# One VectorE run of four products in the expert part: the third tile's squares together, the entering chunk's scaling behind them

## The chip, the cores and the metric

The kernel runs on one core of one Trainium2 chip. The metric is the device time of one execution in microseconds, lower is better. Engines are named as in the profile: PE is TensorE (PEld its weight loads), DVE is VectorE, ACT is ScalarE, POOL is GpSimd, SP is SyncE.

## What is computed

Eight attention and feed-forward layers on 4096 rows of 128 numbers (2 sequences of 2048), then a residual and a norm, and then a mixture of experts that ends the program. Only the second part is touched. Cut to that:

```python
h = layer_norm0(x0 + layers(x0))                      # "z", then "xt"
g = softmax(layer_norm(h, rn_g, rn_b) @ router_w.T)   # 4 experts
top2_w, top2_idx = top_k(g, 2); top2_w /= sum(top2_w) + 1e-8
hid = relu(layer_norm(einsum('bsd,edh->bseh', h, w1), ln_g, ln_b))   # E=4, H=256
expert_out = einsum('bseh,ehd->bsed', hid, w2)
out = layer_norm(sum of the two chosen experts' outputs * top2_w, on_g, on_b)
result = layer_norm0(h + out)
```

## The kernel before, in words

The 4096 rows are eight chunks of 512, each four tiles of 128 rows. The layer part ends about 830 us into the program. The expert part then works as a pipeline over chunks: one pass of `step` (line 1624 for VectorE, with a function of the same name for each engine) takes in chunk k+1 ("enters"), routes chunk k ("routes"), mixes the experts' outputs of chunk k-1 ("mixes") and finishes chunk k-2 ("ends"). `run_moe` calls it nine times, for (it, k) = (0,1), (0,2), (0,3), (0,4), (1,3), (1,4), (2,3), (2,4), (2,5). The first six both enter and route a chunk; the first of them ends none. Each engine has its instructions in an order written out by hand, and semaphores join them.

What matters around the change:

- **The norm of the experts' hidden rows.** Its variance comes from a product with a gram matrix. For tile t, TensorE's `gram` (lines 951 to 953, three matmuls) writes the PSUM bank `Oa`; VectorE's `squares` (line 1342) makes of it four products with `xt`, one for each expert, each with a sum along the row (a read of the accumulator follows each). There is one bank, so `gram` of tile t+1 waits for the four squares of tile t, and `route` (lines 936 to 938, which writes the same bank) waits for those of tile 3. TensorE's order in a step is: hidden 0, gram 0, hidden 1, turn_z, hidden 2, gram 1, hidden 3, hidden 4, gram 2, hidden 5, hidden 6, gram 3, hidden 7, route, turn_x (line 904), expert_out 0 (line 963), turn_std (line 886), expert_out 1 to 3. A `hidden` is four matmuls, lines 922 to 926.
- **The entering chunk.** VectorE's `stats_z` (lines 1274 to 1294) makes its mean and variance; POOL raises the variance to the power -1/2 (line 1764); `scale_x` then waits for that, and makes minus the mean over the deviation (line 1317) and, in three steps that wait for one another (lines 1320, 1323, 1326), a second variance, of which POOL again takes the root (line 1769). ScalarE's `normalised` (line 524, four activations that write `xt`) waits for line 1317, and turn_x for `normalised`.
- **`weave`** takes one piece of each of several sequences in turn. The four squares of tile 2 were woven with the three pieces of `scale_x`, so that the wait for POOL stands behind the first square.
- **Behind the squares** on VectorE: `gates` (lines 1378 to 1440), a chain of small operations. Line 1378 waits for `route`; line 1382 adds `router_b` to the logits, both in SBUF. `split_std` (lines 1353 to 1359) stands among them, and TensorE's turn_std waits for it.
- **POOL's long operations** in a step that ends a chunk: `add_on_b` (line 1785), between its first two powers, and `scale_and_add` (lines 1776 and 1779) behind line 1769. They are 128x512 float32 with both inputs in SBUF.

The two entries of TensorE's order that are waited for here:

```python
pe.wait_ge(square_done, (n - 1) * TE + t * EXPERTS)   # gram of tile t > 0
pe.wait_ge(square_done, n * TE)                       # route
```

Of the kernel before, what the change touches and what calls it, by code (L numbers as in the profile page):

```python
# [38 lines left out]
def build(nc, x_in, w_in, par_in, const_in, w1_in, w2_in, moe_in, row_in, bias_in, out):  # L39
    with ExitStack() as ctx:  # L40
# [246 lines left out]
        def after(engine, semaphore, n):  # L287

            if n > 0:
                engine.wait_ge(semaphore, n)  # L290
# [53 lines left out]
        def upto_chunk(it, k):  # L344
            return it * 2 + (k + 1)

        def tile(t, at=0):
            return slice(at + t * P, at + (t + 1) * P)

        def par_tile(k, t):  # L350
            return tile(t, k % 2 * CH)

        def par_tiles(k):
            return slice(k % 2 * TILES, (k % 2 + 1) * TILES)
# [745 lines left out]
        def _(dve):  # L1100
# [196 lines left out]
            def add_input(it, k):  # L1297
                n = upto_chunk(it, k)
                c = bass.ds((it * 2 + k) * CH, CH)
                dve.wait_ge(xf_done, it * 2 + k + 1)  # L1300
                if n <= 2:
                    dve.wait_ge(var_mm[0], 2 * UNITS)
                else:
                    after(dve, zt_mm, n - 2)
                dve.wait_ge(x0_loaded, 16)
                nc.vector.tensor_tensor(z[:, half(k % 2)], x[:, c], x0[:, c], ALU.add).then_inc(z_done, 1)

            def stats_z(it, k):
                dve.wait_ge(zt_mm, upto_chunk(it, k))
                yield from statistics(Z, it, k, C)  # L1310

            def scale_x(it, k):

                n = upto_chunk(it, k)
                dve.wait_ge(rstd_done[Z], n)
                dve.wait_ge(moments_step[Z], n * MOMENT_STEPS)
                nc.vector.scalar_tensor_tensor(out=minus_mean[Z], in0=mean[Z], scalar=-1.0,
                                               in1=rstd[Z], op0=ALU.mult,
                                               op1=ALU.mult).then_inc(minus_mean_done[Z], 1)
                nc.vector.tensor_tensor(x_var[:, par_tiles(k)], var[Z], rstd[Z][:, :], ALU.mult).then_inc(x_var_done, 1)  # L1320
                yield
                dve.wait_ge(x_var_done, 3 * n - 2)
                nc.vector.tensor_tensor(x_var[:, par_tiles(k)], x_var[:, par_tiles(k)], rstd[Z][:, :], ALU.mult).then_inc(x_var_done, 1)
                yield
                dve.wait_ge(x_var_done, 3 * n - 1)
                nc.vector.tensor_scalar(x_var[:, par_tiles(k)], x_var[:, par_tiles(k)], EPS_OUT, None, ALU.add).then_inc(x_var_done, 1)

            def low_x(it, k):
                n = upto_chunk(it, k)
                c = half(k % 2)  # L1330
                dve.wait_ge(xe_h_done, n)
                nc.vector.tensor_tensor(xe_l[:, c], C[:, :], xe_h[:, c].bitcast(F32), ALU.subtract).then_inc(xe_l_done, 1)

            def squares(it, k, t):

                n = upto_chunk(it, k)
                dve.wait_ge(gram_mm, (n - 1) * TILES + t + 1)
                if t == 0:
                    after(dve, hid_std_done, 2 * (n - 1))
                for e in range(EXPERTS):  # L1340
                    i = t * EXPERTS + e
                    nc.vector.scalar_tensor_tensor(out=unused[:, tile(i % 8)], in0=O[0][:, tile(e)], scalar=1.0,
                                                   in1=xt[:, par_tile(k, t)], op0=ALU.mult, op1=ALU.mult,
                                                   accum_out=hid_var[:, i:i + 1]).then_inc(square_done, 1)
                    yield

            def split_std(it, k):
                n = upto_chunk(it, k)
                parts = std_parts.rearrange("p (t j e) -> p t j e", t=TILES, j=SROWS // EXPERTS)
                std = by_tile(hid_std[:, 0:TE])  # L1350
                high = by_tile(std_h[:, :].bitcast(F32))
                dve.wait_ge(hid_std_done, 2 * n - 1)
                nc.vector.tensor_copy(std_h[:, :], hid_std[:, 0:TE]).then_inc(std_split, 1)
                dve.wait_ge(std_split, 3 * n - 2)
                if n == 1:
                    dve.wait_ge(zeros_set, 1)
                nc.vector.tensor_copy(parts[:, :, 0::8, :],
                                      high.unsqueeze(2).to_broadcast([P, TILES, 2, EXPERTS])).then_inc(std_split, 1)
                nc.vector.tensor_tensor(parts[:, :, 1, :], std, high, ALU.subtract).then_inc(std_split, 1)
# [84 lines left out]
            def mix_tile(it, k, t):  # L1444

                n = upto_chunk(it, k)
                first = ((n - 1) * TILES + t) * EXPERTS
                dve.wait_ge(expert_out_mm, (n - 1) * TILES + t + 1)
                dve.wait_ge(gate_step, n * GATE_STEPS)
                for e in range(EXPERTS):  # L1450
                    c = k % 2 * TE + t * EXPERTS + e
                    o = mix[:, par_tile(k, t)]
                    if e == 0:
                        nc.vector.tensor_scalar(o, MIXED[t % 2][:, tile(e)], gate[:, c:c + 1], None,  # L1454
                                                ALU.mult).then_inc(mix_done, 1)
                    else:
                        dve.wait_ge(mix_done, first + e)
                        nc.vector.scalar_tensor_tensor(out=o, in0=MIXED[t % 2][:, tile(e)], scalar=gate[:, c:c + 1],  # L1458
                                                       in1=o, op0=ALU.mult, op1=ALU.add).then_inc(mix_done, 1)
                    yield  # L1460

            def stats_mix(it, k):
                dve.wait_ge(mix_done, upto_chunk(it, k) * TE)
                yield from statistics(MIX, it, k, mix[:, half(k % 2)])

            def stats_sum(it, k):
                dve.wait_ge(sum_done, upto_chunk(it, k))
                yield from statistics(SUM, it, k, mix[:, half(k % 2)])

            def negate_mean(which, it, k):  # L1470
                dve.wait_ge(rstd_done[which], upto_chunk(it, k))
                dve.wait_ge(moments_step[which], upto_chunk(it, k) * MOMENT_STEPS)
                nc.vector.scalar_tensor_tensor(out=minus_mean[which], in0=mean[which], scalar=-1.0, in1=rstd[which],  # L1473
                                               op0=ALU.mult, op1=ALU.mult).then_inc(minus_mean_done[which], 1)

            def weave(*sequences):


                ended = object()
                left = list(sequences)  # L1480
                while left:
                    left = [sequence for sequence in left if next(sequence, ended) is not ended]
# [140 lines left out]
            def step(it, k, enters, routes, mixes, ends):  # L1623
                none = iter(())
                gating = gates(it, k) if routes else none
                if enters:
                    add_input(it, k + 1)
                weave(squares(it, k, 0) if routes else none, stats_mix(it, k - 2) if ends else none)
                weave(squares(it, k, 1) if routes else none, stats_z(it, k + 1) if enters else none)
                if ends:  # L1630
                    negate_mean(MIX, it, k - 2)
                weave(squares(it, k, 2) if routes else none, scale_x(it, k + 1) if enters else none)
                if routes:
                    weave(squares(it, k, 3))
                weave(itertools.islice(gating, 7))
                if routes:
                    split_std(it, k)
                if enters:
                    low_x(it, k + 1)
                weave(mix_tile(it, k - 1, 0) if mixes else none, itertools.islice(gating, 4))  # L1640
                summing = stats_sum(it, k - 2) if ends else none
                weave(mix_tile(it, k - 1, 1) if mixes else none, itertools.islice(gating, 3), summing)
                weave(mix_tile(it, k - 1, 2) if mixes else none, gating)
                weave(mix_tile(it, k - 1, 3) if mixes else none)
                if ends:
                    negate_mean(SUM, it, k - 2)
# [197 lines left out]
```

## Time and profile before

| | |
|---|---|
| runs | 1032.56, 1033.63, 1033.70 us; median 1033.63 |
| profiled execution: its time | 1032.47 us |
| its span in the trace | 1029.0 us |
| PE busy in the span | 954.8 us (93%) |
| DVE busy | 881.8 us (86%) |
| ACT busy | 825.3 us (80%) |
| POOL busy | 112.3 us (11%) |

The execution's time is 3.47 us longer than its span, the part at both ends that the trace does not cover. Busy shares are of the whole span, and most of it is the layer part. For the change the steady steps of the expert part matter: the passes (0,2) to (1,4) take 22.9 us each, from about 860 to 975 us of the span. In a timeline each row gives start, duration, engine, line and operation, and in brackets how long the engine had stood idle before it and what ended that. "Oa" is the bank of gram and route, "Kt" the unused output of the squares, "Ca" and "Ob" the banks of expert_out, "Cb" the bank of turn_z and turn_x, "rz" the tensor that holds all the small values, "V" the mixed rows.

### The profile page before, as it was taken

Reading aid. Unit: us, or ns where it says so; the run is one execution under the profiler, and the core shown is the slowest. Engines: PE = TensorE matmul, PEld = TensorE weight load, DVE = VectorE, ACT = ScalarE, POOL = GpSimd, SP = SyncE. Lnnn points to the kernel's source line nnn. Section 1 sums busy time; section 2 is a strip of 40 time slices with the busy share of each in tenths; the row PEclk is TensorE's granted clock in tenths of the full one; section 3 lists DMA queues with packets and bytes.
Section 4 is the critical chain, followed back from the end, with each engine's and each line's share of the span. In section 5 each row is a group of like instructions: output and inputs, shape, how many; then the busy total and the mean of one; then the engine's idle time right before and its main releaser. Section 6 shows DMA issues by size and latency. Waiting matters only on the chain. (4 is left out here: it accounts for less than half of the span.)

```text
span 1029.0 us, 13409 instructions
## 1 busy us (share of the span) xinstructions
PE 954.8 (93%) x3621; PEld 607.2 (59%) x3621; DVE 881.8 (86%) x2312; ACT 825.3 (80%) x1334; POOL 112.3 (11%) x113
## 2 busy tenths in 40 slices
PE   5899999999999999999999999999999779999993
PEld 3555555555555555555555555555555458777772
DVE  6768999999999999999999999999988667888864
ACT  4689999999999999999899999999988644444452
POOL 3100000000000000000000000000001202333332
PEclk9999999999999999999999999999999989999997
DMA  8000000000000000020000000000002000000000
GB/s 334 1 0 1 1 1 0 1 1 1 0 1 1 1 0 1 1 83 0 1 6 2 0 1 1 1 1 0 1 1 82 1 1 1 11 12 11 11 21 21
DMA packets 8184, 15.86 MB, mean 15 GB/s; under 512 B 944, under 2 KB 5424, under 8 KB 7984
## 3 DMA queue, kind: packets, MB, share of 16 engines
q1 hardware_dynamic: 7680, 14.82, 4.0%
q8 instruction: 31, 0.51, 0.2%
q14 instruction: 41, 0.34, 0.1%
q10 hardware_dynamic: 432, 0.20, 0.1%
HBM read 12.92 MB, written 2.10 MB: 15 GB/s over the span
## 5 line engine op out<-in xcount | busy, mean ns | idle before, releaser
L487 ACT ACTIVATE hid<-R,par 128x512 f32<-128x512 f32 x224 | 148.5, 698 | 14.2 <-PE R L713 12.2
L813 PE MATMUL Oa<-hid,wraw 128*128 128x512 f32 x256 | 133.6, 604 | 1.5
L813 PE MATMUL Ob<-hid,wraw 128*128 128x512 f32 x256 | 130.3, 592 | 0.0
L711 PE MATMUL R<-x_h,wf_h 128*128 128x512 f32 x224 | 105.6, 471 | 0.5 <-ACT hid L487 0.5
L711 PE MATMUL R<-xr_h,wqkv_h 128*128 128x512 f32 x160 | 87.5, 547 | 14.1 <-DVE cen L1586 10.2
L468 ACT ACTIVATE rs<-SV,eps_ln 128x512 f32<-128x512 f32 x128 | 88.3, 690 | 7.2 <-PE SV L851 5.1
L1189 DVE SCALAR_TENSOR_TENSOR y<-x,par,y 128x512 f32<-128x512 f32 x120 | 87.4, 747 | 4.3 <-ACT y L496 4.0
L1200 DVE TENSOR_TENSOR y_l<-y,y_h 128x512 fp32r<-128x512 f32 x128 | 87.7, 685 | 1.2
L712 PE MATMUL R<-x_l,wf_h 128*128 128x512 f32 x224 | 87.9, 393 | 0.0
L713 PE MATMUL R<-x_h,wf_l 128*128 128x512 f32 x224 | 87.9, 393 | 0.0
L473 ACT ACTIVATE rs<-rs 128x512 f32<-128x512 f32 x128 | 80.7, 631 | 1.2
L851 PE MATMUL SV<-y,mean_all 128*128 128x512 f32 x128 | 66.1, 598 | 2.5 <-ACT y L457 1.8
L1176 DVE SCALAR_TENSOR_TENSOR V<-Q,kv,rz 128x512 f32<-128x512 f32 x64 | 46.6, 748 | 24.1 <-ACT rz L452 24.1
L813 PEld LDWEIGHTS Oa<-hid,wraw 128*128 128x128 f32 x256 | 45.9, 188 | 35.3 <-ACT hid L487 25.9
L711 PEld LDWEIGHTS R<-x_h,wf_h 128*128 128x128 f32 x224 | 42.0, 187 | 41.5 <-issue 35.6
L712 PE MATMUL R<-xr_l,wqkv_h 128*128 128x512 f32 x160 | 63.8, 398 | 0.0
L713 PE MATMUL R<-xr_h,wqkv_l 128*128 128x512 f32 x160 | 63.7, 398 | 0.0
L813 PEld LDWEIGHTS Ob<-hid,wraw 128*128 128x128 f32 x256 | 48.3, 189 | 26.2 <-issue 18.2
L1196 DVE CAST y_h<-y 128x512 fp32r<-128x512 f32 x128 | 55.5, 434 | 9.0 <-PE R L830 6.8
L711 PEld LDWEIGHTS R<-xr_h,wqkv_h 128*128 128x128 f32 x160 | 30.6, 191 | 54.1 <-DVE xr_l L1245 27.9
L562 ACT ACTIVATE reluq<-V,rz 128x128 f32<-128x128 f32 x32 | 13.2, 482 | 60.4 <-DVE rz L1473 44.6
L457 ACT ACTIVATE y<-Ca 128x512 f32<-128x512 f32 x64 | 38.0, 594 | 27.2 <-PE Ca L830 27.2
(216 smaller groups left out, 2434.8 us busy)
## 6 DMA issues: line engine op xcount, KB each, us to landing
wraw<-w_dram SPq DMA_DIRECT2D x7, 768.0 KB, 12.1
x<-x_dram SPq DMA_DIRECT2D x8, 256.0 KB, 5.9
Q<-x_dram SPq DMA_DIRECT2D x1, 2048.0 KB, 7.7
out_dram<-reluq SPq DMA_DIRECT2D x8, 256.0 KB, 2.3
wraw<-w_dram SPq DMA_DIRECT2D x2, 512.0 KB, 5.4
wraw<-w_dram SPq DMA_DIRECT2D x1, 576.0 KB, 6.4
wraw<-row_dram SPq DMA_DIRECT2D x1, 512.0 KB, 5.2
wraw<-bias_dram SPq DMA_DIRECT2D x1, 512.0 KB, 6.4
```

Source lines behind the costliest of these rows:

```text
L468: nc.scalar.activation(rs[:, half(h)], SV[:, :], ACT.Ln, bias=eps_ln[:, :]).then_inc(ln_done[which], 1)
L473: nc.scalar.activation(rs[:, half(h)], rs[:, half(h)], ACT.Exp, scale=-0.5).then_inc(rs_done[which], 1)
L487: nc.scalar.activation(hid[:, m * CH:(m + 1) * CH], HIDDEN[m][:, :], GELU, bias=param(u // 4, BF1 + m % FB)).then_inc(hid_done, 1)
L711: nc.tensor.matmul(bank, w_h, a_h, start=True, stop=False)
L712: nc.tensor.matmul(bank, w_h, a_l, start=False, stop=False)
L713: return nc.tensor.matmul(bank, w_l, a_h, start=False, stop=True)
L813: mm = nc.tensor.matmul(O[h][:, :], raw(u // 4, WF2 + j * P, P), hid[:, m * CH:(m + 1) * CH], start=(j == 0), stop=(j == FB - 1))
L851: mm = nc.tensor.matmul(SV[:, :], mean_all[:, :], y[which][:, half(h)], start=True, stop=True)
L1176: nc.vector.scalar_tensor_tensor(out=V[:, half(h)], in0=Q[:, chunk(u, h)], scalar=kv[:, b:b + 1], in1=rz[:, half(h)], op0=ALU.mult, op1=AL ...
L1189: nc.vector.scalar_tensor_tensor(out=g, in0=t, scalar=b, in1=g, op0=ALU.add, op1=ALU.add).then_inc(y_done[which], 1)
L1196: nc.vector.tensor_copy(y_h[:, half(h)], y[which][:, half(h)]).then_inc(yh_done[which], 1)
L1200: nc.vector.tensor_tensor(y_l[:, half(h)], y[which][:, half(h)], y_h[:, half(h)].bitcast(F32), ALU.subtract).then_inc(yl_done[which], 1)
```

## The change

In VectorE's `step`, the weave of `squares(it, k, 2)` with `scale_x(it, k + 1)` becomes two weaves, one behind the other:

```diff
-                weave(squares(it, k, 2) if routes else none, scale_x(it, k + 1) if enters else none)
+                if routes:
+                    weave(squares(it, k, 2))
+                if enters:
+                    weave(scale_x(it, k + 1))
                 if routes:
                     weave(squares(it, k, 3))
```

VectorE, from the end of `stats_z` to the start of `gates` in pass (0,2); the pieces of difference at the other five passes that enter and route a chunk are the same (the first lacks line 1473):

```order
 L1294 TENSOR_SCALAR rz<-rz 128x4
 L1473 SCALAR_TENSOR_TENSOR rz<-rz 128x4
-L1342 SCALAR_TENSOR_TENSOR Kt,rz<-Oa,x 128x128
+L1342 SCALAR_TENSOR_TENSOR Kt,rz<-Oa,x 128x128 x4
 L1317 SCALAR_TENSOR_TENSOR rz<-rz 128x4
 L1320 TENSOR_TENSOR rz<-rz 128x4
-L1342 SCALAR_TENSOR_TENSOR Kt,rz<-Oa,x 128x128
 L1323 TENSOR_TENSOR rz<-rz 128x4
-L1342 SCALAR_TENSOR_TENSOR Kt,rz<-Oa,x 128x128
 L1326 TENSOR_SCALAR rz<-rz 128x4
-L1342 SCALAR_TENSOR_TENSOR Kt,rz<-Oa,x 128x128 x5
+L1342 SCALAR_TENSOR_TENSOR Kt,rz<-Oa,x 128x128 x4
```

Three squares of tile 2 moved ahead of lines 1317 to 1326; the last four squares shown are those of tile 3. Line 1317, with its wait for POOL, now stands behind four squares instead of one, and the four small operations follow one another.

TensorE in the first pass, from gram 3 to the first turned tile of route; it is the same before and after:

```order
L951 MATMUL Oa<-xr_h,x_h 128x512
L952 MATMUL Oa<-xr_h,x_l 128x512
L953 MATMUL Oa<-xr_l,x_h 128x512
L922 MATMUL R<-x_h,xr_h 128x512
L923 MATMUL R<-x_l,xr_h 128x512
L924 MATMUL R<-x_h,xr_l 128x512
L926 MATMUL R<-xr_h,wf_l 128x512
L936 MATMUL Oa<-rw_h,x_h 128x4
```

Nothing moved here: line 951 waits for the squares of tile 2, line 936 for those of tile 3. No instruction is added or removed on any engine, and no semaphore counts to another number.

## Rows read from the trace of the kernel before

**Rows 1.** Busy time per engine, steady step (0,3): stretch, PE, PEld, DVE, ACT, POOL, clock.

```profile
883.20:906.10 22.90, 21.36 (x134) 17.73 (x133) 18.20 (x113) 10.69 (x26) 7.83 (x7) 1.00 0.05 13
```

**Rows 2.** Waits, five steady steps, 860 to 975 us: total, times, longest.

```profile
PE Oa L951 <- DVE Kt L1342: 5.7, 5, 1.2
```

**Rows 3.** Timeline of DVE, step (0,3): start us, duration us, operation.

```profile
889.66 0.28 DVE L1342 SCALAR_TENSOR_TENSOR Kt<-Oa,x 128x128 f32<-128x128 f32 x1
...
890.80 0.16 DVE L1317 SCALAR_TENSOR_TENSOR rz<-rz 128x4 f32<-128x4 f32 x1 [0.85 <-POOL rz L1764]
...
891.45 0.16 DVE L1326 TENSOR_SCALAR rz<-rz 128x4 f32<-128x4 f32 x1
891.52 0.28 DVE L1342 SCALAR_TENSOR_TENSOR Kt<-Oa,x 128x128 f32<-128x128 f32 x1
...
892.93 0.29 DVE L1342 SCALAR_TENSOR_TENSOR Kt<-Oa,x 128x128 f32<-128x128 f32 x1 [1.12 <-PE Oa L953]
...
893.57 0.29 DVE L1342 SCALAR_TENSOR_TENSOR Kt<-Oa,x 128x128 f32<-128x128 f32 x1
...
895.51 0.17 DVE L1378 TENSOR_TENSOR rz<-Oa,rz 128x16 f32<-128x16 f32 x1 [1.66 <-PE Oa L938]
895.72 0.17 DVE L1382 TENSOR_TENSOR rz<-rz,prep_small 128x16 f32<-128x16 f32 x1
...
897.40 0.17 DVE L1359 TENSOR_TENSOR wraw<-rz,std_h 128x16 f32<-128x16 f32 x1
```

**Rows 4.** Timeline of PE, the same step.

```profile
890.41 0.39 PE L926 MATMUL R<-xr_h,wf_l 128*128 128x512 f32 x1
891.95 0.47 PE L951 MATMUL Oa<-xr_h,x_h 128*128 128x512 f32 x1 [1.15 <-DVE Kt L1342]
...
894.01 0.24 PE L936 MATMUL Oa<-rw_h,x_h 128*128 128x4 f32 x1 [0.20 <-DVE Kt L1342]
...
895.34 0.66 PE L904 MATMUL Cb<-consts,x 128*128 128x128 f32 x4
895.83 1.95 PE L963 MATMUL Ob<-wraw,hid 128*128 128x128 f32 x16
897.62 0.61 PE L886 MATMUL SV<-consts,wraw 128*36 128x128 f32 x4
```

**Rows 5.** Timeline of ACT, the same step.

```profile
892.34 1.49 ACT L524 ACTIVATE x<-Cb,rz 128x128 f32<-128x128 f32 x4
893.85 0.60 ACT L542 ACTIVATE hid<-R 128x512 f32<-128x512 f32 x1
```

**Rows 6.** Timeline of PE, first step (0,1).

```profile
845.73 0.39 PE L924 MATMUL R<-x_h,xr_l 128*128 128x512 f32 x1
845.96 0.39 PE L926 MATMUL R<-xr_h,wf_l 128*128 128x512 f32 x1
846.94 0.47 PE L951 MATMUL Oa<-xr_h,x_h 128*128 128x512 f32 x1 [0.59 <-DVE Kt L1342]
```

**Rows 7.** Timeline of DVE: an unwoven `scale_x`, first chunks.

```profile
816.85 0.15 DVE L1317 SCALAR_TENSOR_TENSOR rz<-rz 128x4 f32<-128x4 f32 x1
...
817.31 0.17 DVE L1326 TENSOR_SCALAR rz<-rz 128x4 f32<-128x4 f32 x1
```

**Rows 8.** Timeline of POOL, step (0,3).

```profile
887.54 1.28 POOL L1785 TENSOR_TENSOR expk<-x,wraw 128x512 f32<-128x512 f32 x1
...
891.69 1.01 POOL L1769 TENSOR_TENSOR rz<-rz,mhalf 128x4 f32<-128x4 f32 x1 [0.92 <-DVE rz L1326]
892.66 1.29 POOL L1776 TENSOR_TENSOR V<-V,wraw 128x512 f32<-128x512 f32 x1
894.03 1.27 POOL L1779 TENSOR_TENSOR V<-V,expk 128x512 f32<-128x512 f32 x1
```

**Rows 9.** DVE line 1280: all of it (ns min/median/max), and one instance of step (0,3).

```profile
L1280 DVE TENSOR_TENSOR rz<-rz x24: 164/166/701, 802.3 to 1022.3; 128x4 f32<-128x4 f32 x24
```

```profile
888.16 0.69 DVE L1280 TENSOR_TENSOR rz<-rz 128x4 f32<-128x4 f32 x1
```

## The prediction

> **What bounds the kernel now.** I read the table of busy time by step first: in a steady step PE works 21.36 of 22.90 us, at the full granted clock, DVE 18.20, ACT 10.69 [rows 1]. So PE is nearly full, and only its few gaps can be won. The view of waits, over the five steady steps, names the largest: gram 3 (line 951) waits for the squares in each, 5.7 us in all [rows 2]. The timelines show why, in step (0,3); the other four read alike. DVE does the first square of tile 2 at 889.66, then stands idle for 0.85 us until POOL's power is there at 890.80, and so issues the fourth square only at 891.52 [rows 3]. PE has ended hidden 6 at 890.80 (890.41 + 0.39), is idle for 1.15 us and starts gram 3 at 891.95, 0.43 us behind that fourth square's start [rows 4]. Everything behind it follows: squares of tile 3 at 892.93, route at 894.01, gates at 895.51 [rows 3, 4]. A wait of DVE that concerns the entering chunk thus holds up a product of the routed chunk.
>
> **What the change moves, in a steady step.** Nothing is added or removed. Step by step:
>
> - Squares of tile 2 in one run. The run of tile 3 shows the pace: first 892.93, fourth 893.57, 0.64 us apart [rows 3]. From 889.66 the fourth now starts at 890.30 instead of 891.52, 1.22 us earlier.
> - Gram 3 starts 0.43 behind that, at 890.73. PE is not in its way: matmuls of a hidden that runs freely start 0.23 us apart (845.73, 845.96) [rows 6], so after the one of 890.41 the next could start at 890.64. Gain so far 1.22 us, and PE's gap is nearly closed.
> - `scale_x` now stands behind the run and ahead of tile 3's squares. POOL's power does not move, so line 1317 still starts at 890.80 (the run's last square, issued at 890.30, ends before it). Unwoven, line 1326 starts 0.46 after line 1317 [rows 7], so at 891.26, and ends 0.17 later, at 891.43; before it ended at 891.61 (891.45 + 0.16). Gram 3's product arrives 0.98 behind its start (892.93 - 891.95), at 891.71. The cover for `scale_x` is thus DVE's old wait for gram 3, with 0.28 us to spare: it costs nothing. Without that cover it would cost up to 0.46 us.
> - POOL's line 1769 follows line 1326 by 0.08 us (891.69 after 891.61) and so comes 0.18 us earlier, and its two long operations with it: line 1779 runs to 895.30 before (894.03 + 1.27) and to 895.12 now [rows 8].
> - Squares of tile 3, route and line 1378 keep their distance to gram 3, and would all come 1.22 earlier: 891.71, 892.79, 894.29. Route's other wait, 0.20 us for DVE [rows 4], stays.
> - ACT: the four normalised tiles start at 892.34 and end at 893.83 [rows 5], earlier by nothing, as they hang on DVE's line 1317 and on work of ACT ahead of them. Turn_x would come at 894.12 (895.34 - 1.22) and still finds them. The last relu, 893.85 with 0.60, ends at 894.45 or sooner; expert_out 0 would come at 894.61 (895.83 - 1.22). Covered, by 0.16 us.
>
> **What takes part of it back.** Line 1382 would now start at 894.50 (895.72 - 1.22), and POOL's line 1779 runs from 893.85 to 895.12. Before, it had ended at 895.30, 0.42 us ahead of line 1382. The trace shows what such a meeting costs: line 1280, an operation of the same kind with both inputs in SBUF, takes 166 ns in the median and up to 701 [rows 9]. The long ones lie under POOL's line 1785: it runs from 887.54 to 888.82 [rows 8], line 1280 is issued at 888.16 and ends at 888.85 [rows 9], 0.03 behind POOL. Squares, with one input in PSUM, run at their usual 0.29 under line 1776 [rows 3, 8], so they are not held. By this row line 1382 ends at 895.15 (895.12 + 0.03) instead of 895.89 (895.72 + 0.17): DVE's gain shrinks from 1.22 to 0.74 us. DVE is then the later of the two: line 1359 ends at 896.83 (897.57 - 0.74), and turn_std, which starts 0.05 behind it (897.62), at 896.88, while PE would have been ready at 896.40 [rows 3, 4]. Both engines are from there on shifted by 0.74.
>
> The Trainium skill states this rule too, in "SBUF — State Buffer", section "Who interferes with whom": a VectorE instruction with two SBUF inputs and a GpSimd instruction that reads SBUF exclude each other, and whichever starts second blocks. It speaks against this change, since it puts line 1382 under line 1779; the trace agrees, with line 1280's 0.69 us.
>
> **The sum.** Five steady steps at 0.74 are 3.70 us. In the first step (0,1) no chunk ends, so lines 1776 and 1779 are absent and nothing is taken back; but PE's gap is smaller: hidden 6 issues its last matmul at 845.96, the next could start at 846.19, and gram 3 starts at 846.94 [rows 6], which gives 0.75. Total 4.45 us. The bounds of the uncertain term, what the meeting costs, are nothing (1.22 in each of five steps, 6.85 in all) and all that the chain allows if line 1382 waits and a further small wait of PE or ACT of 0.4 us comes behind it (0.34 each, 2.45 in all). I take the row of line 1280, as it is the same kind of operation under a POOL operation of the same size. The later steps (2,3) to (2,5) and the layer part are the same code and only shift. Against the profiled execution's own 1032.47 this gives 1028.0; the median of the runs stands 1.16 above it, and would give 1029.2. I name the middle, 1028.6.
>
> **The rivals.**
>
> 1. *No meeting on POOL's port.* Speaks for it: line 1382 has not been seen under a POOL operation, and it is small. Against it: line 1280 is smaller still. Time: 1032.47 - 6.85 = 1025.6. Chance 0.17.
> 2. *The gain is mostly hidden elsewhere.* PE has only 1.54 us free in a step [rows 1], and expert_out 0 finds its relu done by a mere 0.16 us. If the port's delay and waits of this kind add up, less than 0.3 us a step is left: under 2 us in all, 1030.6 to 1032.5. Chance 0.11.
> 3. *The entering chunk becomes the bound: slower.* Line 1317 stands behind a whole run now. If the run starts late (gram 2 late), the mean is late by up to the three squares' 0.64 us; ACT's normalised tiles, and turn_x behind them, follow. The point from which it decides is 892.34, where ACT starts those tiles, against 890.96, where line 1317 ends: 1.38 us to spare. If it were used up and 0.4 us more, six steps would lose 2.4 us: 1034.9. Against it: line 1317 waits 0.85 us for POOL [rows 3], which the 0.64 us of three more squares fit into, so the mean is not made later at all. Chance 0.03.
>
> That the change does not do what it says is excluded by the order: the squares do stand together.
>
> **How the numbers follow.** The forecast (4.45 us, 1028.6) has 0.69. A measurement of this kernel can tell about 0.2% from no change, 2.1 us; the forecast and rival 1 are both beyond it, rival 2 is within, rival 3 beyond on the other side. Faster 0.86, same 0.11, slower 0.03. The range reaches from rival 1 against the profiled execution, 1025.6, to the lower bound of 2.45 us against the median, 1031.2.
>
> **What would show it.** Right: in the new profile's waits, gram 3 no longer waits for the squares in the steady steps, or by less than 0.15 us; line 1317 still starts 1.14 us behind the first square of tile 2, now idle for some 0.2; line 1326 ends before tile 3's squares start; line 1382 takes about 0.65 us in five steps and 0.175 in the others; turn_std waits for DVE, some 0.5 us; a steady step takes about 22.9 - 0.74 = 22.15 us. Wrong: line 1382 at 0.175 everywhere and steps of 21.7 us (rival 1); a new wait of PE at turn_x or expert_out 0 for ACT (rival 2); ACT's normalised tiles idle until line 1317 (rival 3).

## The result, and the profile after

| | kernel before | changed kernel |
|---|---|---|
| median of 5 runs | 1032.72 us | 1027.66 us |
| lowest to highest | 1031.68 to 1033.70 | 1026.88 to 1029.29 |
| profiled execution: its time | 1032.47 us | 1028.26 us |
| its span | 1029.0 us | 1026.2 us |

The ratio is 0.9951, with a 95% interval of 0.9938 to 0.9964: 5.1 us less, by 3.7 to 6.4. The forecast was 4.45 us less, and 1028.6 us. The table's median before is of five runs, three of which are those that the prediction had (their median was 1033.63 us).

The two profiled executions differ by 4.2 us in time but by only 2.8 us in span: the time that the trace does not cover was 3.47 us before and is 2.06 us now. So the effect of the change is read below from stretches of the traces, and its size from the ratio of all runs.

Busy time of one steady step of the changed kernel, (0,3), in the columns of [rows 1]:

```profile
883.20:905.35 22.15, 21.48 (x134) 17.71 (x133) 18.89 (x112) 10.59 (x26) 7.82 (x7) 1.00 0.05 14
```

The same work fills 22.15 us instead of 22.90, still at the full granted clock. DVE's busy time rose from 18.20 to 18.89 us, though it does the same operations: line 1382 is 0.47 us longer, and lines 1317 to 1326, whose times had overlapped with those of the squares, now stand by themselves (about 0.2 us, an estimate from the two timelines). The timeline of DVE in that step, to be laid beside [rows 3]:

```profile
889.87 0.28 DVE L1342 SCALAR_TENSOR_TENSOR Kt<-Oa,x 128x128 f32<-128x128 f32 x1
...
890.50 0.29 DVE L1342 SCALAR_TENSOR_TENSOR Kt<-Oa,x 128x128 f32<-128x128 f32 x1
...
891.01 0.16 DVE L1317 SCALAR_TENSOR_TENSOR rz<-rz 128x4 f32<-128x4 f32 x1 [0.22 <-POOL rz L1767]
...
891.48 0.17 DVE L1326 TENSOR_SCALAR rz<-rz 128x4 f32<-128x4 f32 x1
891.91 0.29 DVE L1342 SCALAR_TENSOR_TENSOR Kt<-Oa,x 128x128 f32<-128x128 f32 x1 [0.26 <-PE Oa L953]
...
894.50 0.17 DVE L1378 TENSOR_TENSOR rz<-Oa,rz 128x16 f32<-128x16 f32 x1 [1.66 <-PE Oa L938]
894.71 0.64 DVE L1382 TENSOR_TENSOR rz<-rz,prep_small 128x16 f32<-128x16 f32 x1
...
896.85 0.17 DVE L1359 TENSOR_TENSOR wraw<-rz,std_h 128x16 f32<-128x16 f32 x1
```

The last square of tile 2 starts 0.63 us behind the first, where it was 1.86 (891.52 - 889.66). DVE still waits for POOL's power at line 1317, but only 0.22 us and behind all four squares. `scale_x` ends before gram 3's product comes. Line 1382 takes 0.64 us instead of 0.17.

PE, beside [rows 4]:

```profile
890.65 0.39 PE L926 MATMUL R<-xr_h,wf_l 128*128 128x512 f32 x1
890.94 0.47 PE L951 MATMUL Oa<-xr_h,x_h 128*128 128x512 f32 x1
...
892.99 0.24 PE L936 MATMUL Oa<-rw_h,x_h 128*128 128x4 f32 x1 [0.19 <-DVE Kt L1342]
...
894.82 1.95 PE L963 MATMUL Ob<-wraw,hid 128*128 128x128 f32 x16
897.08 0.61 PE L886 MATMUL SV<-consts,wraw 128*36 128x128 f32 x4 [0.31 <-DVE wraw L1359]
```

The idle 1.15 us in front of gram 3 (line 951) are gone. In their place PE stands in front of turn_std (line 886) and waits for DVE's line 1359. POOL, beside [rows 8] (its lines have moved down by three: 1767, 1772, 1779, 1782 and 1788 were 1764, 1769, 1776, 1779 and 1785):

```profile
891.73 1.01 POOL L1772 TENSOR_TENSOR rz<-rz,mhalf 128x4 f32<-128x4 f32 x1 [0.75 <-DVE rz L1326]
892.71 1.27 POOL L1779 TENSOR_TENSOR V<-V,wraw 128x512 f32<-128x512 f32 x1
894.05 1.27 POOL L1782 TENSOR_TENSOR V<-V,expk 128x512 f32<-128x512 f32 x1
```

Line 1782 ends at 895.32, line 1382 at 895.35.

### The profile page after: what moved, and what is told of

Its sections match the earlier page's. It is cut to its first block and busy times, and to the rows that moved or that the text cites. A ratio compares the mean times of both kernels' runs of the same rounds, so it can differ in the third digit from the quotient of the medians.

```text
span 1026.2 us, 13409 instructions
## 1 busy us (share of the span) xinstructions
PE 957.0 (93%) x3621; PEld 608.3 (59%) x3621; DVE 885.5 (86%) x2312; ACT 825.4 (80%) x1334; POOL 112.3 (11%) x113
```

## The experiments

Each ratio is to runs of the kernel before on the same chip. The length of a step is read as the distance between the starts of line 1378 in two passes that follow one another. It leaves out the layer part, which differs from one execution to the next: line 1378 first starts anywhere from 831.67 to 835.61 us in these profiles. The column of steps holds these distances in us, six from pass (0,1) to pass (2,3); the second to the fourth are the steady ones. A hold of line 1382 counts in the distance behind its pass.

The column "by the trace" says how many us shorter than before a kernel is, from its trace alone: what the six distances lose, and with it what pass (0,1) loses between the start of gram 2 and line 1378 (6.92 us before, 6.05 to 6.09 in the kernels with the whole change, 6.36 with half of it). "By the runs" is the ratio, in us, with its interval.

| kernel | ratio to before (95%) | by the runs | by the trace | steps | line 1382 |
|---|---|---|---|---|---|
| before | 1 | — | — | 22.13, 22.88, 22.90, 22.87, 23.24, 20.89 | 0.175 |
| changed | 0.9951 (0.9938 to 0.9964) | 5.1 (3.7 to 6.4) | 4.6 | 20.92, 22.14, 22.15, 22.13, 22.48, 21.38 | 0.64 |
| short add on POOL | 0.9917 (0.9903 to 0.9931) | 8.6 (7.1 to 10.0) | 8.0, of it 1.05 at the end of the program | 20.90, 21.67, 21.67, 21.65, 22.01, 20.92 | 0.175 |
| scale_x last | 1.0017 (1.0008 to 1.0026) | -1.8 (-2.7 to -0.8) | -2.4 | 21.13, 23.45, 23.46, 23.46, 23.80, 22.88 | 1.04 |
| wait behind three squares | 0.9966 (0.9954 to 0.9978) | 3.5 (2.3 to 4.8) | 3.4 | 21.57, 22.32, 22.31, 22.31, 22.66, 20.93 | 0.174 |
| root behind the add | 0.9934 (0.9921 to 0.9946) | 6.8 (5.6 to 8.2) | 6.9 | 20.91, 21.67, 21.68, 21.65, 22.03, 20.92 | 0.174 |
| before, root behind the add | 1.0006 (0.9996 to 1.0016) | -0.6 (-1.7 to 0.4) | -0.1 | 22.15, 22.90, 22.89, 22.91, 23.23, 20.92 | 0.174 |
| before, bias add early | 0.9984 (0.9974 to 0.9994) | 1.7 (0.6 to 2.7) | 0.6 | 21.61, 22.35, 22.35, 22.34, 23.59, 22.02 | 0.174 |
| both moves on POOL | 0.9947 (0.9933 to 0.9961) | 5.5 (4.0 to 6.9) | 5.8 | 20.73, 21.51, 21.49, 21.51, 22.72, 22.03 | 0.176 |
| both, bias behind the gates | 0.9916 (0.9903 to 0.9929) | 8.7 (7.3 to 10.0) | 7.8 | 20.74, 21.47, 21.51, 21.51, 21.85, 20.91 | 0.175 |
| root behind the add, again | 0.9931 (0.9919 to 0.9944) | 7.1 (5.8 to 8.4) | 6.9 | 20.91, 21.68, 21.66, 21.67, 22.01, 20.93 | 0.175 |

The figure by the trace lies inside the interval of the runs in every row.

The first theory is that of the prediction: the fourth square of tile 2 sets gram 3 and all behind it, 1.22 us a step are won by it, and POOL's long reads take 0.48 of them back at line 1382. The rival for that second part is that line 1382 is long for another reason. What the expectations call the port theory is the reading of [rows 9]: a DVE operation with both inputs in SBUF, issued under one of POOL's long operations, ends only behind it.

**Take POOL's read away.** Only 4 of the 512 columns are added, so the sum leaves out most of the residual:

```diff
-nc.gpsimd.tensor_tensor(o, o, xb[:, half(k % 2)], ALU.add).then_inc(sum_done, 1)
+nc.gpsimd.tensor_tensor(o[:, 0:4], o[:, 0:4], xb[:, k % 2 * CH:k % 2 * CH + 4], ALU.add).then_inc(sum_done, 1)
```

> The changed kernel, but POOL's second long operation (line 1782, 1779 before) adds only 4 of the 512 columns, so the residual is left out of most of the sum. Port theory: POOL's last long read then ends about 1.3 us before line 1382 is issued; line 1382 takes 0.175 us in all eight instances, a steady step shortens from about 22.15 to about 21.7 us, and the kernel stands 6.9 us below the one before (the changed kernel: 5.1). Rival (line 1382 is long for a reason of its own, for instance because it comes sooner behind route): it stays at 0.65 us in five steps, and the time is that of the changed kernel.

Timelines of POOL, then of DVE, in that kernel:

```profile
894.22 0.20 POOL L1782 TENSOR_TENSOR V<-V,expk 128x4 f32<-128x4 f32 x1
```

```profile
894.89 0.17 DVE L1382 TENSOR_TENSOR rz<-rz,prep_small 128x16 f32<-128x16 f32 x1
```

Line 1382 is issued 0.21 us behind line 1378 (894.68) as in the changed kernel, and takes 0.17. The step is 21.67 us, 1.22 under that of before, as in the working. The kernel stood 8.6 us under the one before (0.9917; 7.1 to 10.0), more than the 6.9 expected. Of that surplus 1.05 us has another cause: the shorter add also shortens the end of the program, which from the last line 1378 on takes 42.5 us here and 43.5 to 43.6 in all the other kernels. The rival falls by the steps: a shorter operation on POOL alone gives the 0.48 us back.

**Put more of POOL's reads over the gates.**

```diff
-if enters:
-    weave(scale_x(it, k + 1))
 if routes:
     weave(squares(it, k, 3))
+if enters:
+    weave(scale_x(it, k + 1))
```

> The changed kernel, but scale_x stands behind the squares of tile 3 too. Gram 3 stays as early as in the changed kernel. Line 1317 comes 1.8 us later, ACT's normalised tiles 0.4, and POOL's line 1772 and both long operations about 1.8 us later. Port theory: line 1382 falls under the first long operation and line 1389 under the second; both are held, line 1389 ends about 0.6 us later than before the change, and the kernel is slower than the one before by 2 to 3 us. Rival (no hold by POOL): only the 0.4 us of ACT count against the 1.22, and the kernel is faster than the one before by about 4 to 5 us.

DVE in that kernel, and POOL under it:

```profile
895.16 0.17 DVE L1378 TENSOR_TENSOR rz<-Oa,rz 128x16 f32<-128x16 f32 x1 [1.10 <-POOL rz L1772]
895.37 1.04 DVE L1382 TENSOR_TENSOR rz<-rz,prep_small 128x16 f32<-128x16 f32 x1
896.65 1.10 DVE L1389 TENSOR_TENSOR rz<-rz 128x16 f32<-128x16 f32 x1
```

```profile
895.11 1.27 POOL L1779 TENSOR_TENSOR V<-V,wraw 128x512 f32<-128x512 f32 x1
896.46 1.27 POOL L1782 TENSOR_TENSOR V<-V,expk 128x512 f32<-128x512 f32 x1
```

Line 1382 ends at 896.41, 0.03 behind line 1779 (896.38); line 1389 at 897.75, 0.02 behind line 1782 (897.73). Two holds, each as long as what is left of POOL's operation. Steady steps are 0.57 us longer than before, near the 0.6 expected, and the kernel is slower by 1.8 us (0.8 to 2.7), where 2 to 3 were expected and the trace gives 2.4. The first distance gains 1.00 us here (21.13 against 22.13), since no long operation of POOL lies over the gates of pass (0,1). The view puts line 1378's wait down to POOL's root, but that is not what it waited for: in the kernel's text line 1378 waits for the root of the chunk it routes, which POOL made a step earlier. It starts 0.29 us behind the start of route's last matmul (894.87), as in the changed kernel (894.50 and 894.21); the root just happens to end shortly before. In the version with the root moved, below, line 1378 starts at 893.25 while that root still runs (893.11 to 894.12).

**Half the change.** Written against the changed kernel:

```diff
-weave(squares(it, k, 2))
-weave(scale_x(it, k + 1))
+third = squares(it, k, 2)
+weave(itertools.islice(third, 3))
+weave(scale_x(it, k + 1), third)
```

(the conditions on passes left as they were)

> Half the change: three squares of tile 2 in a run, then lines 1317 and 1320, then the fourth square, then lines 1323 and 1326. Theory (gram 3 hangs on the fourth square alone, and the fourth square on the wait for POOL): line 1317 starts where it did, 1.14 us behind the first square, the fourth square 0.15 behind it, gram 3 0.43 behind that; 0.57 us of gain in each of six steps, hardly any hold of line 1382 (under 0.2 us), 3 to 3.4 us below the kernel before. Rival (what counts is the three small operations taken out from between the squares): only their 0.4 us are to be had, of which two thirds are here, 1.5 us in all.

DVE, then PE:

```profile
890.57 0.16 DVE L1317 SCALAR_TENSOR_TENSOR rz<-rz 128x4 f32<-128x4 f32 x1 [0.43 <-POOL rz L1766]
890.65 0.15 DVE L1320 TENSOR_TENSOR rz<-rz 128x4 f32<-128x4 f32 x1
890.72 0.28 DVE L1342 SCALAR_TENSOR_TENSOR Kt<-Oa,x 128x128 f32<-128x128 f32 x1
```

```profile
891.16 0.47 PE L951 MATMUL Oa<-xr_h,x_h 128*128 128x512 f32 x1 [0.59 <-DVE Kt L1342]
```

Gram 3 starts 0.44 us behind the fourth square, as before. A steady step is 22.31 us, 0.57 under before, and the kernel 3.5 us under (2.3 to 4.8). Line 1382 is not seen to be held: it is issued at 894.93, and POOL's last long operation ends at 894.97. So the wait still lies in front of a square here and costs 0.6 of the 1.2 us. The rival expected 1.5 us in all, outside the interval. This also shows how little the whole change has over the half: 0.17 us a step (22.31 against 22.14), because what comes earlier than POOL's end is held up to it.

**Move POOL out of the way.** The root of line 1772 (1769 before) belongs to the entering chunk and is read a step later. In the changed kernel it is put behind the two long operations:

```diff
                 if enters:
                     to_minus_half(0, it, k + 1)
-                    x_to_minus_half(it, k + 1)
                 if ends:
                     scale_and_add(it, k - 2)
+                if enters:
+                    x_to_minus_half(it, k + 1)
```

> The changed kernel, and on POOL the second root of the entering chunk (line 1769 before) moved behind scale_and_add; nobody needs it before the next step. Port theory: the two long operations start about 0.95 us sooner, as soon as ACT has normed the mix, and end before line 1382 is issued: line 1382 takes 0.175 us everywhere, a steady step takes about 21.7 us, and the kernel stands about 6.9 us below the one before, 2.4 below the changed one. Rival (line 1382 long of its own): as the changed kernel.

And the same edit in the kernel before, where it should do nothing:

> The kernel before, with POOL's second root moved behind scale_and_add and nothing else. There line 1382 comes 0.4 us behind POOL's long operations, so there is nothing to win: port theory, the same time as before, within 0.3 us. Rival (the move is worth something of its own): 2 us or more below.

POOL, then DVE, in the changed kernel with this move:

```profile
891.89 1.26 POOL L1782 TENSOR_TENSOR V<-V,expk 128x512 f32<-128x512 f32 x1
893.11 1.01 POOL L1772 TENSOR_TENSOR rz<-rz,mhalf 128x4 f32<-128x4 f32 x1
```

```profile
893.46 0.17 DVE L1382 TENSOR_TENSOR rz<-rz,prep_small 128x16 f32<-128x16 f32 x1
...
893.87 0.18 DVE L1389 TENSOR_TENSOR rz<-rz 128x16 f32<-128x16 f32 x1
```

Steady steps of 21.67 us, and 6.8 us under before (0.9934; 5.6 to 8.2). In the kernel before the move is worth nothing (1.0006, 0.9996 to 1.0016; a steady step 22.90). So what it gains is a loss that the change had brought.

**The same kind of hold elsewhere.** Line 1280 had been held in the kernel before already [rows 9]. POOL's `add_on_b` was therefore put at the start of its step:

```diff
-                if ends:
-                    to_minus_half(1, it, k - 2)
                 if mixes:
                     add_on_b(it, k - 1)
+                if ends:
+                    to_minus_half(1, it, k - 2)
```

In the kernel before:

> The kernel before, with POOL's add_on_b ahead of its power for the mix, so that it runs at the start of the step, where VectorE reads PSUM. Port theory: line 1280 of the entering chunk takes 0.17 us everywhere instead of 0.69, the squares of tile 2 and the power come 0.52 us sooner, and so does gram 3: 5 steady steps give 2.6 us, the last steps up to 1.5 more (line 1473 was held there). Rival (a hold on VectorE costs nothing, since PE is the bound): no difference.

In the changed kernel, with the root behind the add as well:

> The changed kernel with both moves on POOL: the second root behind scale_and_add, and add_on_b at the start of the step. Neither line 1280 nor line 1382 is held. Theory: VectorE then wins 1.22 + 0.52 us a step, but PE can give only 1.15 + 0.2 and is the bound: steps of 21.4 to 21.6 us, the wait for squares gone, the kernel 7.5 to 9 us below the one before. Rival (VectorE still bounds, PE's gaps don't matter): 9.5 us or more below.

The second missed, and the first missed in its late steps. The steady steps do what was said (22.35, 0.54 under before; and 21.5), and line 1280 takes at most 0.169 us. But the two steps behind them are longer than without the move: 23.59 and 22.02 against 23.24 and 20.89; 22.72 and 22.03 against 22.03 and 20.92. The whole was 0.9984 (0.6 to 2.7 us under, where 2.6 and up to 1.5 more were expected), and 0.9947 (4.0 to 6.9 under, 7.5 to 9 expected), no better than the plain change. Nor did line 1473 give the 1.5 us hoped for. It is free (0.16 us at 978.71 and 998.72, where it took 1.25 at 979.02 and 998.99 before), but neither of the two stretches got shorter: the end of the program from the last line 1378 on stays at 43.56 us, and the last distance, in the version further below in which nothing is held, is 20.91 against 20.89. Those holds had cost nothing. DVE in the kernel with both moves, in pass (1,3), where it goes wrong, and POOL:

```profile
945.35 1.07 DVE L1440 TENSOR_TENSOR rz<-rz 128x16 f32<-128x16 f32 x1
```

```profile
945.09 1.29 POOL L1788 TENSOR_TENSOR expk<-x,wraw 128x512 f32<-128x512 f32 x1
```

Line 1788, moved off line 1280, now lay over the last of the gates: in the steady steps line 1440 starts 0.10 us before it (923.48 against 923.58), in the late ones behind it. Whether that is the whole cause was tried by a wait in `add_on_b`:

```diff
                 pool.wait_ge(xt_done, n * TILES)
+                pool.wait_ge(gate_step, n * GATE_STEPS)
```

> The changed kernel with both moves on POOL, and add_on_b waits for the last of the gates (line 1440), so that it can't run under it. In the run without that wait line 1440 was held in the late steps, 1.07 and 1.26 us instead of 0.16, and the gain was lost there. Port theory: lines 1280, 1382 and 1440 and line 1473 are all free; steady steps stay at 21.5 us, the step behind them takes under 22.0 instead of 22.7 and the one after under 21.0 instead of 22.0; 8 to 10 us below the kernel before, 1.5 to 2.5 below the one with the root moved alone. Rival (moving add_on_b costs the late steps something else): the late steps stay at 22.7 and 22.0, 6 us below the kernel before.

Line 1440 then (nanoseconds, least, median, most), first in the kernel with both moves, then with the wait added:

```profile
L1440 DVE TENSOR_TENSOR rz<-rz x8: 165/165/1257, 838.2 to 989.7; 128x16 f32<-128x16 f32 x8
```

```profile
L1440 DVE TENSOR_TENSOR rz<-rz x8: 165/168/177, 836.0 to 986.0; 128x16 f32<-128x16 f32 x8
```

The late steps are 21.85 and 20.91, as expected, so the hold of line 1440 was their whole loss, and the kernel is at 0.9916 (0.9903 to 0.9929), a median of 1023.33 against 1031.89 us. The version with the root alone ran beside it again:

> The changed kernel with the second root alone moved behind scale_and_add, a second time, beside the one above on the same chip: 6.9 us below the kernel before.

It gave 0.9931 (0.9919 to 0.9944), median 1025.14. The version with both moves and the wait beats the kernel before by 8.7 us (7.3 to 10.0). Over the version with the root alone it is 1.8 us of median ahead, but the two intervals overlap; the traces account for 0.9 us of it (7.8 against 6.9). In a steady step PE is then nearly full: of 21.50 us it works 21.10.

```profile
871.50:893.00 21.50, 21.10 (x135) 17.80 (x134) 17.89 (x112) 10.61 (x27) 7.87 (x7) 1.00 0.05 13
```

## Why the prediction was right

By its own steps:

- *The run of squares, 1.22 us earlier.* Confirmed: 0.63 us from first to fourth square, and the full 1.2 us a step wherever line 1382 is not held (steps of 21.67 with the short add and with the root moved).
- *Gram 3 close behind hidden 6.* It starts 0.29 us behind hidden 6's last matmul (890.94 - 890.65); 0.32 was the working (890.73 - 890.41).
- *`scale_x` is covered.* It ends at 891.65 (891.48 + 0.17), tile 3's squares start at 891.91: 0.26 us to spare, 0.28 forecast.
- *ACT covers its part.* PE does not wait for it at turn_x or expert_out 0; expert_out 0 starts 3.88 us behind gram 3 (894.82 - 890.94), as before (895.83 - 891.95).
- *The hold of line 1382.* Taken from line 1280, it was to last until 0.03 us behind POOL's end, and did: 0.65 us expected, 0.64 measured. One experiment cut POOL's operation short and one moved it earlier, and both gave the 0.48 us back; a third put a second line under a long operation as well and made the kernel slower. This is what separates the forecast from rival 1, which had only the first half of the mechanism: 6.85 us.
- *A wait in front of turn_std.* There, 0.31 us on the matmul and up to 0.5 on its weight load. DVE, not PE, is the later engine, as said.
- *The sum.* From pass (0,1) to pass (2,3) the profile shows 131.20 us instead of 134.91, so 3.71 us, where 3.70 was forecast for five steady steps: the first distance gains the whole 1.21, the next four 0.74 to 0.76, and the last, which has the fifth hold and no gain of its own, loses 0.49. The sixth term, 0.75 us in the first pass, was of the right kind and a little small. From gram 2's start to line 1378 in pass (0,1) both kernels run at the full granted clock, the kernel before in 6.92 us and the changed one in 6.06, so 0.86 us. Of it 0.76 lies between gram 2 and gram 3. Together the trace shows 4.57 us where 4.45 was forecast. The rows, PE and DVE, first before, then after (gram 3 before is in [rows 6]):

```profile
843.58 0.47 PE L951 MATMUL Oa<-xr_h,x_h 128*128 128x512 f32 x1
...
850.50 0.17 DVE L1378 TENSOR_TENSOR rz<-Oa,rz 128x16 f32<-128x16 f32 x1 [1.66 <-PE Oa L938]
```

```profile
845.38 0.47 PE L951 MATMUL Oa<-xr_h,x_h 128*128 128x512 f32 x1
...
847.98 0.39 PE L951 MATMUL Oa<-xr_h,x_h 128*128 128x512 f32 x1
...
851.44 0.17 DVE L1378 TENSOR_TENSOR rz<-Oa,rz 128x16 f32<-128x16 f32 x1 [1.66 <-PE Oa L938]
```

- *What hides the sixth term.* From line 1378 of the pass before to that of pass (0,1) the changed kernel took 17.46 us, not less than the 17.25 of before. The difference arose ahead of gram 2, where the change moves nothing: that part took 11.40 us at a mean granted clock of 0.68 against 10.33 at 0.76, so about 7 us of it ran at the lower of the two levels (1.2 GHz) where about 5 did before. It varies from kernel to kernel (10.3 to 11.6 us), while the part behind gram 2 is at the full clock in all of them and takes 6.92 or 6.93 us in the three with the old order of squares.
- *Where luck helped.* The forecast made from the profiled execution, 1028.0 us, is close to the 1028.26 of the one after. But 1.4 of the 4.2 us between those two lie outside the traces, and the layer part and the start of the expert part were 0.7 and 1.1 us slower after. That agreement proves nothing; the steps do.
- *Its bounds.* The measured ratio's interval, 3.7 to 6.4 us, holds 4.45; rival 1's 6.85 lies outside. Rival 3's wait of ACT for line 1317 did not come up in the changed kernel. It showed up only where line 1317 was put behind tile 3's squares as well: there line 1317 ended at 893.59 and ACT, idle for 0.34 us, started its normalised tiles at 893.67 (the profile names no releaser; that it is line 1317 is read from the 0.08 us between them).

## What to carry to other kernels

When an instruction waits for something that only later work needs, look for who is waiting for what is queued behind it; here a wait for the entering chunk held a product of the routed one, and moving it back was worth more than all the small operations it carried. When work is moved earlier on VectorE, look which GpSimd operations it now lies under: here operations with both inputs in SBUF were held to the end of GpSimd's 512-column ones, so the gain was cut to what GpSimd left. And before giving up such a gain, ask which of GpSimd's operations is not urgent: moving one of them gave all of it back.

## What the runs showed of the hardware that was not expected

- The hold is exact. In the expert part of the eleven traces, 75 instances of five DVE lines (1280, 1382, 1389, 1440, 1473) are held under a 128x512 operation of POOL, issued 0.05 to 0.66 us into it, and each ends 0.02 to 0.03 us behind POOL's end as the profile gives it.
- Not every GpSimd operation that is long in time holds. In the version with the root moved, line 1382 (893.46) and line 1389 (893.87) both lie under line 1772, a power over 4 columns that takes 1.01 us (893.11 to 894.12), and take 0.17 and 0.18 us. So it is in all five such passes, and again in the second run of that version. Under the 512-column operations of 1.27 us the same lines were held to 0.02 or 0.03 us behind their end. The Trainium skill says in "SBUF — State Buffer", section "SBUF: two separate sides", that the shared pair is taken for the whole instruction; of the long operations the traces agree, of this power they show otherwise. Whether its few columns or the kind of operation make the difference, no run here shows.
- A fixed order is not enough to avoid a hold. In the kernel with both moves POOL's line 1788 starts 8.75 us behind line 1378 in the passes (0,2) to (1,3). Line 1440 starts 8.65 behind it in the first three, 0.10 us ahead of POOL, and takes 0.165 us; in pass (1,3) it starts 9.01 behind, and takes 1.07, and in pass (1,4) 1.26. That DVE comes later there is so in the kernel before too (9.00 against 8.65): it stands idle for 0.26 us in front of a line 1454 in pass (1,3), whose releaser the profile does not name. One semaphore wait on POOL, which has time to spare, took both holds away.
